# Two key/value projections moved ahead of waits on TensorE, and two wide GpSimd adds issued tile by tile

## The edit

GpSimd's two adds over four tiles (128 x 1024) are each issued as four adds of one tile (128 x 256). TensorE does the key/value projection of tile 0 ahead of the attention product rather than behind it, and that of tile 1 ahead of the turning of `attn` rather than behind it. ScalarE and VectorE take the banks M in the new order; VectorE's `make_k` of tile 0 now stands between the two passes of `make_attn`.

```diff
 def rows_plus_bo(h):
-    pool.tensor_tensor(x_bo[:, h.par], x_bo[:, h.par], bo_all[:, None, :].to_broadcast([P, NT, E]),
-                       ALU.add).then_inc(x_bo_made, 1)
+    for t in range(NT):
+        rows = pool.tensor_tensor(x_bo[:, h.par, t], x_bo[:, h.par, t], bo_all[:], ALU.add)
+    rows.then_inc(x_bo_made, 1)
...
 def first_rows(h):
-    pool.tensor_tensor(x1_e[:, h.par], x1_e[:, h.par], e_all[:, None, :].to_broadcast([P, NT, E]),
-                       ALU.add).then_inc(x1_e_made, 1)
+    for t in range(NT):
+        pool.tensor_tensor(x1_e[:, h.par, t], x1_e[:, h.par, t], e_all[:],
+                           ALU.add).then_inc(x1_e_made, 1)
...
 # TensorE, half(h)
     project_q(h.ahead(2), 0, fu)
+    project_kv(0, mu)
 attend(h, 0, tu)
 attend(h, 1, tu)
 if h.n >= 2:
     feed_2(h.ahead(-2), NT - 1, mu)
 attend(h, 2, tu)
 attend(h, 3, tu)
 if near:
-    project_kv(0, mu)
+    project_kv(1, mu)
 pe.wait_ge(t_drained, attn_drained)
 (turn attn)
 if near:
-    project_kv(1, mu)
     project_q(h.ahead(2), 1, fu)
...
 # ScalarE, half(h)
-if h.n >= 2:
-    mu.take()
 if near:
     exps_q(h.ahead(2), 0, fu)
     keys_values(h.ahead(2), 0, mu)
+if h.n >= 2:
+    mu.take()
...
 # VectorE, half(h)
 make_attn(h, tu, 0)
+if near:
+    make_k(h.ahead(2), 0, mu)
 if h.n >= 2:
     make_y2(h.ahead(-2), NT - 1, mu)
 make_attn(h, tu, 2)
 if near:
     make_q(h.ahead(2), 0, fu)
-    make_k(h.ahead(2), 0, mu)
 lo_parts(a_hi_made, h.at(EC), at_hi, at_lo, tu)
```

More of the change, by code:

```diff
@@ L455, in half @@
                     power2(h.ahead(-1))
-                    pool.wait_ge(x1_e_made, h.at(1, 0))
+                    pool.wait_ge(x1_e_made, h.at(NT, 0))
                     take_mean2(h.ahead(-1))
@@ L475, in _ @@
             a, b = Half(NH - 2), Half(NH - 1)
-            pool.wait_ge(x1_e_made, a.n)
+            pool.wait_ge(x1_e_made, NT * a.n)
             power2(a.ahead(-1))
@@ L490, in _ @@
             make_out(b.ahead(-2))
-            pool.wait_ge(x1_e_made, NH)
+            pool.wait_ge(x1_e_made, NT * NH)
             power2(b)
@@ L1361, in _ @@
             dve.wait_ge(r2_made, b.at(3, 3))
-            dve.wait_ge(x1_e_made, NH)
+            dve.wait_ge(x1_e_made, NT * NH)
             for t in range(NT):
```

## The program it belongs to

```python
q = feature_map(x @ Wq.T + bq)          # elu + 1, 16 heads of 16
k = feature_map(x @ Wk.T + bk)
v = x @ Wv.T + bv
KV = einsum('bhsd,bhsm->bhmd', k, v)
Z = 1.0 / (einsum('bhsd,bhd->bhs', q, k.sum(axis=2)) + 1e-06)
attn = einsum('bhsd,bhmd,bhs->bshm', q, KV, Z)
x = layernorm(x + attn @ Wo.T + bo)
h = layer_norm(x, ln1_g, ln1_b)
h = gelu(h @ ternary_quant(w1).T + b1)
h = layer_norm(h, ln2_g, ln2_b)
x = layernorm(x + h @ ternary_quant(w2).T + b2)
```

## Baseline

| what | before |
|---|---|
| time, median of 3 (lowest to highest) | 673.96 us (673.2 to 676.23) |
| profiled execution, its own time / its span | 673.21 us / 671.5 us |
| TensorE matmul, busy | 610.0 us (91%) |
| VectorE, busy | 559.3 us (83%) |
| ScalarE, busy | 386.7 us (58%) |
| GpSimd, busy | 364.1 us (54%) |
| chain that ended last | TensorE 47%, VectorE 33%, issue 13%, ScalarE 4% |
| `g_lo` on VectorE (L1093) | 128 of them, mean 1199 ns |
| GpSimd's add L377 / L448 | 16 each, mean 2630 ns / 2604 ns |

### Its profile

The page is one execution under the profiler, slowest core; times in us unless marked ns, Lnnn a source line. Parts: engine busy times, 40 slices in busy tenths (PEclk is TensorE's granted clock), DMA queues, the critical chain, the costliest instruction groups (busy, mean ns, idle before and its releaser), DMA issues.

```text
span 671.5 us, 12005 instructions
## 1 busy us (share of the span) xinstructions
PE 610.0 (91%) x3878; PEld 529.5 (79%) x3878; DVE 559.3 (83%) x1335; ACT 386.7 (58%) x657; POOL 364.1 (54%) x461
## 2 busy tenths in 40 slices
PE   5995799899999999999999999999999999988795
PEld 4784588887888888788888878888887878977685
DVE  5875887779898789988898798987899888978887
ACT  6633757366574756657475665747466575604461
POOL 1205119067392846739283673928367391874763
PEclk9997999899999999999999999999999999989798
DMA  8300111011102011100201011020100101000002
GB/s 295 136 4 30 31 32 33 1 33 53 43 0 94 0 62 31 62 31 0 94 0 62 31 61 32 0 94 0 62 31 32 33 0 64 1 32 1 0 32 95
DMA packets 8384, 29.09 MB, mean 43 GB/s; under 512 B 1058, under 2 KB 1444, under 8 KB 8100
## 3 DMA queue, kind: packets, MB, share of 16 engines
q1 hardware_dynamic: 8208, 28.71, 12.2%
q10 hardware_dynamic: 148, 0.02, 0.0%
HBM read 20.33 MB, written 8.39 MB: 43 GB/s over the span
## 4 chain that ended last, share of the span: by engine, by line
PE 47%; DVE 33%; issue 13%; ACT 4%; POOL 1%; DMA 1%; DVEq 0%; ACTq 0%; SPq 0%; POOLq 0%
PE M L607 11%; DVE g_lo L1093 9%; PE F L589 7%; PE M L528 6%; PE T L504 6%; DVE st L1019 5%; PE state L541 4%; PE F L516 4%; PE T L567 3%; DVE y L1038 3%; DVE z L1059 3%; DVE st L1042 3%; PE T L555 2%; ACT g_hi L833 2%; DVE y L1070 2%
## 5 line engine op out<-in xcount | busy, mean ns | idle before, releaser
L1093 DVE SCALAR_TENSOR_TENSOR g_lo<-g,vec,g_hi 128x512 fp32r<-128x512 f32 x128 | 153.3, 1199 | 28.2 <-ACT g_hi L833 28.0
L828 ACT ACTIVATE g<-F,b_all,step 128x512 f32<-128x512 f32 x128 | 99.5, 777 | 77.4 <-PE F L589 77.0
L607 PE MATMUL M<-w_t,g_hi 128*128 128x256 f32 x496 | 126.7, 293 | 2.5 <-DVE g_lo L1093 2.5
L433 POOL TENSOR_TENSOR r<-var,minus_half 128x4 f32<-128x4 f32 x16 | 17.4, 1090 | 200.1 <-DVE var L1051 200.1
L607 PE MATMUL M<-w_t,g_lo 128*128 128x256 f32 x496 | 123.5, 284 | 0.0
L815 ACT ACTIVATE v_sb<-M 128x256 f32<-128x256 f32 x64 | 24.6, 385 | 146.2 <-PE M L530 146.2
L589 PE MATMUL F<-at_hi,w_t 128*128 128x512 f32 x256 | 107.1, 418 | 0.0
L589 PE MATMUL F<-at_lo,w_t 128*128 128x512 f32 x256 | 101.2, 395 | 0.0
L607 PEld LDWEIGHTS M<-w_t,g_hi 128*128 128x128 f32 x496 | 95.0, 192 | 4.3 <-DVE g_lo L1093 2.9
L607 PEld LDWEIGHTS M<-w_t,g_lo 128*128 128x128 f32 x496 | 95.3, 192 | 1.2
L1019 DVE BATCH_NORM_STATS2 st<-T 128x6 f32<-128x512 f32 x128 | 87.7, 688 | 6.2 <-PE T L504 6.1
(11 more groups left out here) (168 smaller groups left out, 1447.9 us busy)
## 6 DMA issues: line engine op xcount, KB each, us to landing
xt_raw<-in_x_turned SPq DMA_DIRECT2D x16, 512.0 KB, 3.8
x_bo<-in_x SPq DMA_DIRECT2D x16, 512.0 KB, 3.4
out<-y SPq DMA_DIRECT2D x15, 512.0 KB, 2.9
g<-in_w SPq DMA_DIRECT2D x2, 1024.0 KB, 9.6
attn<-in_wkv SPq DMA_DIRECT2D x1, 512.0 KB, 5.7
out<-y SPq DMA_DIRECT2D x2, 256.0 KB, 2.0
y<-in_wq SPq DMA_DIRECT2D x1, 256.0 KB, 2.8
y<-in_wo SPq DMA_DIRECT2D x1, 256.0 KB, 11.6
```

The lines of the kernel that those rows point to most:

```text
L607: mm = pe.matmul(rows[:, 0:E], part[:, h.par, j, t * P:t * P + P], w2_t[:, j], start=(j == 0 and part is g_hi), stop=(j == HC - 1 and part ...
L828: act.activation(g[:, j], F[bank][:], ACT.Gelu, scale=step[:, 0:1], bias=b1_all[:, j:j + 1]).then_inc(gelu_made, 1)
L1093: dve.scalar_tensor_tensor(g_lo[:, h.par, j], g[:, j], vcol("g2", j), f32(g_hi[:, h.par, j]), ALU.mult, ALU.subtract).then_inc(g_lo_made, 1)
```

## A guess before measuring

VectorE was taken to bound the kernel around the attention product, TensorE from attn's turning to Wo. 1.5 us leaving less 0.4 us returning gave about 1.1 us in 14 halves, 15 us: 658.5 us, range 650 to 667 us.

## Timing with the edit

The kernel now needs 5.3% less time.

The kernel after takes 639.25 us (median of 4 runs, 637.35 to 639.44), against 675.1 us for the kernel before in the same comparison: a ratio of 0.9465, 95% interval 0.9432 to 0.9498. That is 5.3% faster and outside the range that was forecast.

What follows compares the result with a forecast made beforehand.

Steps and rivals of the forecast that it cites:

- the 15 us of the sum: Whole kernel: 1.5 us leave the path, 0.4 us come back, about 1.1 us in each of 14 halves.
- a g_lo loses 1.5 us to the add of e: VectorE: a g_lo that meets GpSimd's 2.68 us add takes 2.24 us, otherwise 0.74 us; splitting saves a third to two thirds.
- the 0.4 us of the make_k: VectorE, between its two attention passes: one make_k costs about 0.4 us, paid for by the split adds.
- TensorE's idle time ahead of the turning: Around the attention product, TensorE waits for VectorE's attn and statistics: 1.2 us idle in each half, to be filled.
- 0.4 us come back: Around the attention product: of the 1.5 us moved there, 0.4 us return because the idle time doesn't hold all.
- The projection of keys and values of tile 1: Between attn's turning and the Wo product: on the chain with its bias row, 1.5 us that the change takes out.
- The high and low parts of attn: Behind attn's turning: still ready when TensorE comes, since ScalarE no longer makes keys just there; no size given.
- The prediction's 1.1 us per half: Net gain in each of the 14 halves that project ahead, 15 us in all.
- The other side: VectorE sets attn's turning: tile 0 delays it 1.5 us, make_k 0.4 us; 0.4 us lost per half, 680 us; slower: 0.06.

## Review

### Why the prediction was wrong

The prediction was 658.5 us, 650 to 667 us; the kernel took 639.25 us. The direction was right, and the change brought 36 us, more than twice the 15 us of the sum.

**The main cause.** The change does two things that gain apart from each other, and the sum held one. With the new order of the projections alone, GpSimd's adds wide, the kernel took 656.61 us (ratio to the kernel before 0.9758); with the adds split alone 648.95 us (0.9648); with both 639.25 us (0.9465). The larger part is the split of the wide adds. `g_lo`, the low part of the gelu rows that VectorE makes, takes 0.74 us by itself; where it meets a wide add it stands until the add is over (2.24 to 3.01 us), and that delay is on the path.

**The step that failed.** The prediction said that VectorE holds TensorE up ahead of the turning of attn, that a g_lo loses 1.5 us to the add of e there, and that the split, which would take a third to two thirds of that away (0.5 to 1.0 us), pays for the 0.4 us of the make_k put between the attention passes. It then gave the split no term in the sum. The split alone took the stretch from the projection of queries to the turning of attn from 8.65 to 7.37 us, 1.28 us in each half of 512 tokens: VectorE set the pace there (8.68 of 8.70 us busy), and what it gets back leaves the path until TensorE is full. The stretch in front of it, where the add of bo meets another g_lo, went from 18.26 to 17.79 us. That second meeting had no place in the prediction.

**The idle time was mis-sized.** TensorE's idle time ahead of the turning was put at 1.2 us per half, from the waits that the trace names. In the kernel after, TensorE fills that stretch without a gap: 8.27 us, of which 1.51 us are the added projection, so its other work is 6.76 us. In 8.65 us before, that left 1.9 us idle. The busy time of the profile, 7.56 of 8.70 us, hides part of it, as the same work is booked as more when it stops in between: eight attention matmuls take 1.09 us in one run and 0.73 us twice in two. The forecast had 0.4 us come back because the idle time was too small (1.5 less 1.2 would be 0.3); in fact the stretch got shorter, by 0.38 us, with 1.5 us more work in it.

**What held.** The projection of keys and values of tile 1 stood on the path behind the turning of attn, with 1.5 us: the stretch from there to the product with Wo went from 4.14 to 2.68 us, and with tile 1 put back there and all else changed the kernel took 660.55 us. The high and low parts of attn were ready in time: TensorE was busy for all 2.69 us of that stretch. With the adds wide, the stretch ahead of the turning grew by 0.23 us (8.88 for 8.65 us), where the make_k alone had been put at 0.4 us; why less wasn't followed. The prediction's 1.1 us per half, 15 us in all, is near what the new order alone brought, 1.18 us and 17 us in all, but that agreement is in part luck: the prediction counted on the split to pay for the make_k, and without it the term that came back was smaller than its 0.4 us.

**The other side.** It was feared that VectorE sets the turning, so that tile 0 ahead of the attends delays it by its full 1.5 us and the make_k by 0.4 us more, and the kernel takes 680 us. VectorE did set it with the adds wide, but TensorE had room for tile 0: the turning came 0.23 us later, not 1.9 us. A part of the fear was sound: with the adds split, tile 0 ahead of the attends and nothing behind them, the kernel took 660.55 us, against 648.95 us with tile 0 behind them.

**The sum by the stretches.** A half took 39.05 us before and 36.74 us after: 2.31 us less, 32 us in 14 halves, of 36 us between the two spans; the rest lies at the loop's two ends and wasn't followed. The parts alone, 1.18 us for the order and 1.75 us for the split, make 2.93 us. Together they give 0.6 us less, since TensorE is full in the stretch ahead of the turning once both are in (8.27 of 8.27 us); with the split alone it was already full there in every other half (6.94 of 6.94 us). With the whole change but the add of e wide, the kernel took 652.2 us: the split of that add alone is worth some 13 us of the 36, by the medians.

### What to carry to other kernels

Where an engine is busy all through a stretch and the next one waits, look for instructions of one kind that differ in length there (0.74 and 2.24 us here): the longer ones can hold waits that the profile books as work, and shortening what they meet is a term of the sum, not a margin. Measure the room in a stretch as its length less the work in it, taken where that work runs without gaps, not only as the waits that the trace names (1.9 us here, not 1.2). Put movable work where another engine has a fixed piece to do between two of yours (1.3 us behind the attends here). A projection of 1.5 us moved out of that place with nothing put in cost 0.8 us in each half; put in, it cost 0.08 us.

### What the runs showed of the hardware

A g_lo on VectorE, which reads two operands in SBUF, and a wide add of GpSimd did not share the time when they met: a g_lo took 2.94 us beside an add of 2.41 us, ending 0.55 us after it, and 0.73 us alone. Two others, of 2.24 and 3.01 us, ended 0.55 and 0.56 us after their adds. With the add in four pieces, a g_lo that started 0.02 us behind it, as in the first case, took 1.27 us. Over all 128 of them, the view of the line gives the shortest, median and longest in ns, before and after:

```profile
L1093 DVE SCALAR_TENSOR_TENSOR g_lo<-g,vec,g_hi x128: 726/872/3009, 68.4 to 654.1; 128x512 fp32r<-128x512 f32 x128
L1095 DVE SCALAR_TENSOR_TENSOR g_lo<-g,vec,g_hi x128: 726/880/1328, 66.8 to 618.4; 128x512 fp32r<-128x512 f32 x128
```

VectorE's statistics of the gelu rows, which read PSUM, took 0.69 us in either kernel (0.70 us at most of 128). This is what the Trainium skill, page SBUF — State Buffer, section "Who interferes with whom", says: a VectorE instruction with two SBUF inputs contends with a GpSimd instruction that reads SBUF, and the second to issue is blocked until the first ends. By that rule the length of GpSimd's instruction bounds VectorE's loss, and the trace agrees. Which of the two issued first can't be read in the closest meeting: the g_lo of 3.01 us is booked 0.04 us ahead of its add.

Not expected was how much GpSimd pays in turn. Its pieces took 722 ns at the least but 1171 ns on average in the x + bo add, 64 of them 72.9 us where 16 wide ones took 42.0 us. At 722 ns each the 64 would take 46 us, so most of the difference is not the price of cutting the add up but, it seems, of the meetings. VectorE pays there too: its `xt_lo` (the low part of the turned x), which now runs beside the pieces of that add, went from 1.21 to 1.75 us (median of 15). The whole of GpSimd's busy time rose by 24.6 us (364.1 to 388.7 us) and VectorE's fell by 30.0 us (559.3 to 529.3 us): the cost of the meetings moved in the main from the engine that set the pace to one that was busy 54% of the time.
